# A mixture-of-experts stage with its tokens gathered once into a dense transposed list

## What was changed

The sorted list is kept dense: no padding between experts. A first table gives the token of each dense position; GpSimd gathers the list in 17 pieces of 128 rows, and each piece is transposed and scaled once into one SBUF tile of 2080 columns and 128 of margin. A block is then a range of 128 columns of it: VectorE reads the first column's number from SBUF into a register and copies the range into a ring of four; columns behind the block's own belong to the next expert and are computed in vain. The two weight matrices of an expert are stored side by side and loaded by one transfer of 512 KB into a ring of eight. The first sixteen blocks are written out ahead of the loop, with eight blocks a trip in the loop; the second matmul of a block comes two blocks behind its first. A second table, made in the course of the first eight blocks, gives for each block slot the row of the result (token, and first or second choice); GpSimd scatters a block's real rows there. Behind the loop the results are loaded by plain transfers. The zeroing of the result rows falls away, and the sums of the shared expert and of the second biases move from ahead of the loop to behind it.

The core of the diff; the removed lines of the loop stand in the kernel above.

```diff
-U = 4
-NCOL = (NBLK // U + 2) * U
-NOUT = (NBLK // U + 1) * U + 1
+U = 8
+PEEL = 2
+TABLE_AT = 7
+RING = 4
+NCOL = (NBLK // U + 1) * U
...
+        ring = carve(R3, [[F1 + 4 * D]] * 7)
+        xsr, = carve(R3[:, 7 * (F1 + 4 * D):], [[RING, CAP]])
+        last_slot, hpre, ysb = carve(R5, [[F1 + 4 * D], [RING, 4 * CAP], [U, D]])
+        ring = ring + [last_slot]
+        xg, = carve(R4[:, 2 * NI * D:], [[NCH, D]])
+        xTs, = carve(R2[:, 9664:], [[2 * N + CAP]])
+        ixs = sb("ixs", [128, U], U32)
...
+            def load(j, at):
+                e = sp.value_load(bexp[0:1, at], min_val=0, max_val=E1 - 1)
+                sp.dma_start(ring[j], a["experts_w"][bass.ds(e, 1)].rearrange("o p f -> (o p) f")).then_inc(s[f"w_in{j}"], 16)
+            for j in range(U):
+                load(j, slice(j, j + 1))
...
+            for b in range(U, PEEL * U):
+                sp.wait_ge(s["y_ps"], b + 1)
+                load(b % U, slice(b, b + 1))
+            with sp.Fori(PEEL, n_trips) as it:
                 for j in range(U):
+                    sp.wait_ge(s["y_ps"], it * U + (j + 1))
                     sp.sem_inc(s["sp_rd"], 1)
+                    load(j, bass.ds(it * U + j, 1))
+            sp.wait_ge(s["cmbs"], 1)
+            for q in range(RING):
+                sp.wait_ge(s[f"yr_out{q}"], n_trips * (16 * U // RING))
+                sp.sem_inc(s["sp_rd"], 1)
+            for c, (lo, hi) in enumerate(TAIL):
+                for k in range(2):
+                    for g, end, r in even(lo, hi):
+                        src = yrow_dram[k * N + 128 * g:k * N + 128 * (end - 1) + r].rearrange("(g p) d -> p g d", p=r)
+                        sp.dma_start(yl[0:r, k * NG + g:k * NG + end, :], src).then_inc(s[f"yl_in{c}"], 16)
...
+            for j in range(NJ):
+                r = rows(j % NG)
+                pe.wait_ge(s["tabs_in"], j + 1)
+                last = mm(PS[:, 6, 0:NCH], ohA[0:r, j, :], ohB[0:r, j, 0:NCH], start=j == 0, stop=j == NJ - 1)
+            last.then_inc(s["tab_ps"], 1)
+            keep_warm(1, 7)
...
+            def turn(c):
+                n = min(128, 2 * N - 128 * c)
+                pe.wait_ge(s[f"g_in{c % RING}"], 16 * (c // RING + 1))
+                tr(PS[:, 4 + c % RING, 0:n], xg[0:n, c, :], ident[0:n, 0:n]).then_inc(s["t_ps"], 1)
+            def first(j):
+                for c in range(4):
+                    last = mm(PS[:, j % RING, c * CAP:(c + 1) * CAP], ring[j][:, c * 128:(c + 1) * 128], xsr[:, j % RING, :],
+                              start=True, stop=True)
+                last.then_inc(s["h_ps"], 1)
+            def second(j):
+                for c in range(4):
+                    last = mm(PS[:, 4 + j % RING, 128:256], hs[:, j % RING, c * CAP:(c + 1) * CAP],
+                              ring[j][:, F1 + c * D:F1 + (c + 1) * D], start=c == 0, stop=c == 3)
+                last.then_inc(s["y_ps"], 1)
...
+            turn(0)
+            for b in range(PEEL * U):
+                if b >= RING - 1:
+                    pe.wait_ge(s["ysbs"], b + 2)
+                if b == TABLE_AT:
+                    pe.wait_ge(s["ohps"], NJ)
+                    for j in range(NJ):
+                        r = rows(j % NG)
+                        last = mm(PS[:, 4 + (b + 1) % RING, 256:256 + NCOL], ohP[0:r, j, :], ohQ[0:r, j, :], start=j == 0, stop=j == NJ - 1)
+                    last.then_inc(s["tabp_ps"], 1)
+                if b + 1 < NCH:
+                    turn(b + 1)
+                pe.wait_ge(s[f"w_in{b % U}"], 16 * (b // U + 1))
+                pe.wait_ge(s["xs_w"], b + 1)
+                first(b % U)
+                if b >= 2:
+                    pe.wait_ge(s["hss"], b - 1 + RING)
+                    second((b - 2) % U)
+            with pe.Fori(PEEL, pe_trips) as it:
+                for j in range(U):
+                    pe.wait_ge(s[f"w_in{j}"], it * 16 + 16)
+                    pe.wait_ge(s["xs_w"], it * U + (j + 1))
+                    first(j)
+                    pe.wait_ge(s["hss"], it * U + (j - 1 + RING))
+                    pe.wait_ge(s["ysbs"], it * U + (j - 1))
+                    second((j - 2) % U)
+            pe.wait_ge(s["hss"], pe_trips * U + RING)
+            pe.wait_ge(s["ysbs"], pe_trips * U)
+            second(U - 2)
+            second(U - 1)
             pe.wait_ge(s["cmbs"], 1)
+            pe.wait_ge(s["ysbs"], pe_trips * U + RING - 2)
+            keep_warm(0, 1)
...
+            for g in range(NG):
+                shared_out(g)
...
+                    act.wait_ge(s["hps"], it * U + (j + 1))
+                    squash(j)
+                    k = (j - 2) % U
+                    act.wait_ge(s["y_ps"], it * U + (j - 1 + U))
+                    act.wait_ge(s[f"yr_out{k % RING}"], it * (16 * U // RING) + 16 * ((j - 2 - U) // RING + 1))
+                    nc.scalar.activation(ixs[:, k:k + 1], tabp[:, bass.ds(it * U + (j - 2), 1)], ACT.Copy)
+                    leave(k)
...
+            def one_hot(j, row, block, n, ident_of):
+                v.tensor_scalar(row[:, j, :], iot16[:, :], slot[:, 3, j:j + 1], None, ALU.is_equal)
+                return v.tensor_scalar(block[:, j, 0:n], iot16[:, 0:n], slot[:, 2, j:j + 1], ident_of[:, j:j + 1], ALU.is_equal, ALU.mult)
...
+            for j in range(NJ):
+                one_hot(j, ohA, ohB, NCH, token).then_inc(s["tabs_in"], 1)
+            dve.wait_ge(s["tab_ps"], 1)
+            v.tensor_scalar(tabd[:, :], PS[:, 6, 0:NCH], -1.0, 0.0, ALU.add, ALU.max).then_inc(s["tabs"], 1)
+            places(2)
...
+            def take(c):
+                n = min(128, 2 * N - 128 * c)
+                dve.wait_ge(s["t_ps"], c + 1)
+                v.tensor_scalar(xTs[:, 128 * c:128 * c + n], PS[:, 4 + c % RING, 0:n], col(G1), col(B1), ALU.mult, ALU.add)\
+                    .then_inc(s["t_sb"], 1)
+            def window(j, at):
+                first = dve.value_load(offs[0:1, at], min_val=0, max_val=2 * N - 1)
+                v.tensor_copy(xsr[:, j % RING, :], xTs[:, bass.ds(first, CAP)]).then_inc(s["xs_w"], 1)
+            def biased(j, at):
+                bias = b1blk[:, :, at].to_broadcast([128, 4, CAP])
+                v.tensor_tensor(hpre[:, j % RING, :].rearrange("p (c q) -> p c q", c=4),
+                                PS[:, j % RING, :].rearrange("p (c q) -> p c q", c=4), bias, ALU.add).then_inc(s["hps"], 1)
...
+            def extra(b):
+                if b < 6:
+                    for j in range(3 * b, 3 * b + 3):
+                        one_hot(j, ohP, ohQ, NCOL, signed).then_inc(s["ohps"], 1)
...
+            take(0)
+            dve.wait_ge(s["t_sb"], 1)
+            window(0, slice(0, 1))
+            for b in range(PEEL * U):
+                if b + 1 < NCH:
+                    take(b + 1)
+                    dve.wait_ge(s["t_sb"], b + 2)
+                if b == TABLE_AT:
+                    decode()
+                if b + 1 >= RING:
+                    dve.wait_ge(s["h_ps"], b + 2 - RING)
+                window((b + 1) % U, slice(b + 1, b + 2))
+                extra(b)
+                dve.wait_ge(s["h_ps"], b + 1)
+                if b >= RING:
+                    dve.wait_ge(s["hss"], b + 1)
+                biased(b % U, slice(b, b + 1))
+            with dve.Fori(PEEL, dve_trips) as it:
+                for j in range(U):
+                    dve.wait_ge(s["h_ps"], it * U + (j + 2 - RING))
+                    window((j + 1) % U, bass.ds(it * U + (j + 1), 1))
+                    dve.wait_ge(s["h_ps"], it * U + (j + 1))
+                    dve.wait_ge(s["hss"], it * U + (j + 1))
+                    biased(j, bass.ds(it * U + j, 1))
...
+            for c in range(NCH):
+                n = min(128, 2 * N - 128 * c)
+                if c >= RING:
+                    pool.wait_ge(s[f"g_in{c % RING}"], 16 * (c // RING))
+                pool.indirect_dma_start(out=xg[0:n, c, :], out_offset=None, in_=xrow_dram,
+                                        in_offset=bass.IndirectOffsetOnAxis(ap=tabd[0:n, c:c + 1], axis=0),
+                                        bounds_check=last_x, oob_is_err=False).then_inc(s[f"g_in{c % RING}"], 16)
+            def scatter(j, index):
+                pool.indirect_dma_start(out=yrow_dram, out_offset=bass.IndirectOffsetOnAxis(ap=index, axis=0),
+                                        in_=ysb[:, j, :], in_offset=None,
+                                        bounds_check=last_y, oob_is_err=False).then_inc(s[f"yr_out{j % RING}"], 16)
+            pool.wait_ge(s["tabp"], 1)
+            for b in range(PEEL * U):
+                pool.wait_ge(s["ysbs"], b + 1 + RING)
+                if b >= RING:
+                    pool.wait_ge(s[f"yr_out{b % RING}"], 16 * (b // RING))
+                scatter(b % U, tabp[:, b:b + 1])
+            with pool.Fori(PEEL, pool_trips) as it:
                 for j in range(U):
+                    pool.wait_ge(s["ysbs"], it * U + (j + 1 + RING))
```

(173 more changed lines are left out.)

197 lines of the change are left out of this document (79 added, 118 removed).

## The program it belongs to

```python
h = _ln(x, ln1_g, ln1_b).reshape(T, D)
...
vals, idx = jax.lax.top_k(probs, K)              # K = 2 of E = 64 experts
w = vals / jnp.sum(vals, axis=-1, keepdims=True)
combine = jnp.zeros((T, E), x.dtype).at[jnp.arange(T)[:, None], idx].set(w)
eh = jax.nn.silu(jnp.einsum('td,edf->tef', h, W1) + b1)   # 128 -> 512
eo = jnp.einsum('tef,efd->ted', eh, W2) + b2              # 512 -> 128
moe = jnp.einsum('te,ted->td', combine, eo)
shared = (jax.nn.silu(h @ Ws1 + bs1) @ Ws2 + bs2) * SHARED_SCALE
hmoe = (moe + shared).reshape(B, S, D)
f = _ln(hmoe, ffln_g, ffln_b)
f = jax.nn.silu(f @ Wf1 + bf1) @ Wf2 + bf2
return x + hmoe + f
```

## The kernel as it stood

| what | before |
|---|---|
| time, median of 3 | 314.05 us (313.03 to 314.07) |
| profiled execution, its own time | 316.93 us |
| profiled execution, span | 315.0 us |
| busy, share of the span | PE 88%, PE weight load 75%, DVE 59%, ACT 38%, POOL 47% |
| moved by DMA | 44.66 MB, mean 142 GB/s |
| in 180 to 200 us | DMA engines 98% busy, 313 GB/s, PE busy 19.58 of 20 us |
| in 200 to 220 us | DMA engines 96% busy, 309 GB/s, PE busy 20.00 of 20 us |
| in 220 to 240 us | DMA engines 98% busy, 314 GB/s, PE busy 19.97 of 20 us |
| bias added, L1393 (DVE) | 48 times, 691 ns each |
| transposed tokens scaled, L1384 (DVE) | 49 times, 410 ns each |
| gather of a block, L1573 (POOL) | 51 times, 1026 ns of issue each |
| gather of results, L1605 (POOL) | 18 times, 985 ns of issue each |

### One profiled run, no edit

The page is one execution under the profiler, slowest core; times in us unless marked ns, Lnnn a source line. Parts: engine busy times, 40 slices in busy tenths (PEclk is TensorE's granted clock), DMA queues, the critical chain, the costliest instruction groups (busy, mean ns, idle before and its releaser), DMA issues.

```text
span 315.0 us, 5964 instructions
## 1 busy us (share of the span) xinstructions
PE 277.8 (88%) x1729; PEld 236.2 (75%) x1730; DVE 184.8 (59%) x471; ACT 118.9 (38%) x266; POOL 147.6 (47%) x202
## 2 busy tenths in 40 slices
PE   8959777756998999968999999999999998998746
PEld 8837455545887954655877999999999998887635
DVE  2795797269497345787933555555555556068630
ACT  4343836720754261233211343443434334016431
POOL 0650110999970000495035555555666662477600
PEclk9977977985999999987965999999999999999978
DMA  7999300000000000022272899999999994111010
GB/s 275 403 331 331 96 0 0 2 0 1 0 0 2 0 2 1 0 63 68 73 226 84 229 321 316 297 313 323 323 292 311 305 322 137 42 50 52 27 33 18
DMA packets 40249, 44.66 MB, mean 142 GB/s; under 512 B 4399, under 2 KB 26022, under 8 KB 39978
## 3 DMA queue, kind: packets, MB, share of 16 engines
q1 hardware_dynamic: 30394, 38.03, 37.2%
q10 hardware_dynamic: 7632, 4.29, 4.5%
q0 software_dynamic: 2208, 2.15, 2.6%
HBM read 36.33 MB, written 10.38 MB: 148 GB/s over the span
## 4 chain that ended last, share of the span: by engine, by line
PE 51%; DVE 19%; POOL 10%; issue 9%; DMA 5%; ACT 5%; SPq 1%; POOLq 0%; DVEq 0%; ACTq 0%
PE PS L783 8%; PE PS L761 8%; PE PS L442 6%; POOL R L1605 5%; POOL R L1573 3%; DMA R<-in_L_ffn_W 3%; DVE kern L1234 2%; DMA R<-moe_rows,ixg 2%; PE PS L453 2%; PE PS L717 1%; PE PS L632 1%; PE PS L470 1%; PE PS L821 1%; PE PS L644 1%; PE PS L829 1%
## 5 line engine op out<-in xcount | busy, mean ns | idle before, releaser
L1573 POOL DMA_INDIRECT R<-moe_rows,ixg x51 | 52.3, 1026 | 38.7 <-POOL ixg L1589 23.6
L1024 ACT ACTIVATE R<-R 128x512 f32<-128x512 f32 x48 | 30.3, 630 | 65.2 <-DVE R L1393 65.2
L783 PE MATMUL PS<-R 128*128 128x128 f32 x384 | 53.7, 284 | 1.2 <-DMA R<-in_L_ffn_W 0.6
L1393 DVE TENSOR_TENSOR R<-PS,b1blk 128x512 f32<-128x512 f32 x48 | 33.2, 691 | 36.5 <-PE PS L783 35.1
L761 PE MATMUL PS<-R 128*128 128x128 f32 x392 | 52.7, 278 | 0.8 <-ACT R L1024 0.8
L783 PEld LDWEIGHTS PS<-R 128*128 128x128 f32 x384 | 48.1, 197 | 3.7 <-issue 3.1
L761 PEld LDWEIGHTS PS<-R 128*128 128x128 f32 x392 | 48.6, 195 | 1.0 <-issue 1.0
L442 PE MATMUL PS<-cst 128*128 128x256 f32 x130 | 34.1, 418 | 0.4 <-ACT R L1016 0.4
L442 PEld LDWEIGHTS PS<-cst 128*128 128x128 f32 x130 | 27.1, 211 | 5.2 <-ACT R L1016 0.6
L1384 DVE TENSOR_SCALAR R<-PS,small 128x128 f32<-128x128 f32 x49 | 20.0, 410 | 9.0 <-PE PS L756 2.5
L1605 POOL DMA_INDIRECT R<-moe_out_rows,yix x18 | 17.7, 985 | 12.3 <-DMA moe_out_rows<-R 7.1
(11 more groups left out here) (317 smaller groups left out, 521.5 us busy)
## 6 DMA issues: line engine op xcount, KB each, us to landing
R<-in_L_ffn_W SPq DMA_DIRECT2D x96, 256.0 KB
moe_out_rows<-zeros SPq DMA_DIRECT2D x1, 5440.0 KB, 29.6
moe_out_rows<-R ACTq DMA_DIRECT2D x49, 64.0 KB
R<-in_L_ffn_W SPq DMA_DIRECT2D x2, 1024.0 KB, 11.4
R<-in_patches SPq DMA_DIRECT2D x2, 512.0 KB, 6.4
R<-moe_rows,ixg POOLq DMA_INDIRECT x51
cst<-in_constants SPq DMA_DIRECT2D x1, 725.0 KB, 8.6
moe_rows<-R SPq DMA_DIRECT2D x1, 520.0 KB
```

Source lines behind the costliest of these rows:

```text
L783: last = mm(PS[:, j, c * CAP:(c + 1) * CAP], w1r[:, j, c * 128:(c + 1) * 128], xsr[:, j, :], start=True, stop=True)
L1024: nc.scalar.activation(hs[:, j, :], hpre[:, j, :], ACT.Silu).then_inc(s["hss"], 1)
L1393: v.tensor_tensor(hpre[:, j, :].rearrange("p (c q) -> p c q", c=4), PS[:, j, :].rearrange("p (c q) -> p c q", c=4), bias, ALU.add).then_in ...
L1573: pool.indirect_dma_start(out=xg[:, j, :], out_offset=None, in_=xrow_dram, in_offset=bass.IndirectOffsetOnAxis(ap=ixg[:, j:j + 1], axis=0) ...
```

## Expected

The prediction took the kernel to be bound by the expert loop and the tail behind it. Savings of 4 us in the loop, 2 us ahead of it and 4 us in the tail took 314 to 304 us, range 294 to 314 us.

## On the chip

New time over old: 1.045, so slower.

The kernel became slower: 328.88 us median of 3 runs (326.55 to 331.64) against 314.05 us; ratio 1.045, 95% interval 1.035 to 1.055. The run of 331.64 us was in a slower state and is left out of the ratio. The profiled execution took 326.55 us with a span of 324.4 us.

A forecast was written before the change was run, and what follows sets the result against it.

The forecast's parts named there:

- sixteen blocks at 2.2 us each, 35 us: First sixteen expert blocks, with VectorE's copy, offset read, one-hots and sums added: 2.2 us each, within 95 us for all 48.
- The rival that was named: Expert loop: VectorE's offset read costs 0.75 us, blocks take 2.9 then 2.1 us, 323 us in total; slower had chance 0.12.
- DMA stops setting the pace: Other 32 expert blocks: fewer gathered pieces, only real rows written, loads eight blocks ahead, so 1.87 us a block.
- The loop begins 2 us earlier: Ahead of the loop: one-hots made under the table's matmuls and shared-expert sums moved behind the loop, about 2 us earlier.
- The tail: 4 us forecast: Behind the loop: plain loads replace row gathers, leaving VectorE's 4.4 us a chunk, 13 us for three; 4 us saved.

## Looking back

### Why the prediction was wrong

The change was forecast to save 10 us, to 304 us; it cost 15 us, 328.88 us against 314.05 us. The main cause: in the sixteen blocks that are written out ahead of the loop, each transpose of a gathered piece shares its PSUM bank with an earlier block's result and waits for ScalarE to copy that out, which closes a chain through TensorE, VectorE and ScalarE that goes round once a block. With the transposes in banks of their own the kernel took 310.86 us instead of 328.88 us, and the sixteen blocks 42.0 us instead of 60.8 us. The smaller cause is where VectorE's offset read stands, behind a wait for its own scaling: with the read ahead of that wait as well, the blocks took 34.4 us, against 33.9 us before the change.

Point by point:

- **The step that failed: sixteen blocks at 2.2 us each, 35 us.** They took 60.8 us, 3.8 us each. The prediction named what VectorE would have to do more and gave 2.2 us, without a sum and without a wait of one engine for another, so it treated the engines' work as overlapping. Here no engine could run ahead: the transpose waited for a copy-out that stood behind the last SiLU, and VectorE's preparation for the next block stood ahead of the bias that this SiLU needs. So the durations add up: transpose 0.35, scaling 0.42, read and its gaps 0.75, copy 0.23, one-hots 1.13, bias 0.61, SiLU 0.63, copy-out 0.17 us and 0.1 us of gaps make the 4.4 us of a block with one-hots. VectorE itself was busy 30.9 of 60.8 us. The bank has its wait for a reason: the Trainium skill (PSUM — Partial Sum Buffer, "PSUM bank collisions raise a hardware error") says that two engines may not be in one bank on the same partitions at once, even at different columns. The code keeps to this by that wait; no run here shows what happens otherwise.

- **The rival that was named: the offset read at 0.75 us a block, 323 us.** The size was right (0.75 us between scaling and copy), the place was not, and that its time came near the measured one is luck. It gave 2.9 us to each of the first sixteen blocks, which took 3.8 us, and 2.1 us to the others. The others took 1.79 us with the same read in every one, since there the read goes on while the bias is added, and the copy (L1426) begins 0.16 us behind the bias (L1431):

```profile
250.55 0.69 DVE L1431 TENSOR_TENSOR R<-PS,b1blk 128x512 f32<-128x512 f32 x1 [0.70 <-PE PS L758]
251.40 0.23 DVE L1426 COPY R<-R 128x128 f32 x1 [0.16 <-issue]
```

  In the sixteen blocks the read counted because it stood behind a wait for VectorE's own scaling: with the same reads moved ahead of the scaling the kernel took 319.54 us instead of 328.88 us, and with none at all 318.41 us. So the reads' place is the smaller part of the loss, 9 us, and the bank the larger, 18 us. The Trainium skill (DMA: Bandwidth & Descriptors, "Latency and other measured facts") gives some 600 ns as the least that a `tensor_load` takes; the trace does not agree: the load itself, the first piece of a read, takes 0.30 us, and with the register arithmetic behind it 0.67 us pass to the end of the last piece.

- **DMA stops setting the pace; 1.87 us a block in the loop: right in size, half right in its reason.** Blocks 16 to 46 took 55.38 / 31 = 1.79 us each, which is two groups of matmuls at 0.89 us and nothing else. This gave 6.2 us, and the DMA engines fell from 95% to 80% busy. But DMA had not set most of the pace before: the same blocks took 61.55 / 31 = 1.99 us each, and one that waited for nothing took 1.89 us of TensorE's own work, a transpose (L756) and two groups. Here is one, from its transpose to the next block's first matmuls, in the timeline before the change:

```profile
216.23 0.27 PE L756 MATMUL PS<-cst,R 128*128 128x128 f32 x1
216.34 1.06 PE L783 MATMUL PS<-R 128*128 128x128 f32 x8
...
218.23 1.06 PE L783 MATMUL PS<-R 128*128 128x128 f32 x8
```

  Of the 0.20 us saved in a block, 0.10 us is the transpose, which left the loop, and 0.10 us the waits and gaps.

- **The loop begins 2 us earlier: 3.4 us, but not for the reason given.** The one-hots were to hide under the table's matmuls. The 36 small ones took from 149.54 to 156.07 us, 6.5 us, where the three large operations before took 3.3 us, and the first gather took 5.8 us among the weight loads of the first eight blocks. From the sum of the routing one-hots to block 0 the new kernel took 24.8 us and the old one 22.5 us. The gain came from further ahead: that sum was formed at 140.49 us instead of 146.14 us. Of these 5.7 us, 3.3 are there before the last layer norm's statistics. The other 2.3 us go with GpSimd, which was filling index tables and zeros until 136.36 us before the change and begins that layer norm at 130.95 us after it. Which removed piece of work did how much was not tried.

- **The tail: 4 us forecast, 8.0 us found from the start of block 47 on.** The forecast of 9.4 us to the first combine and 13 us from there to the fourth held: 8.7 and 13.3 us. The term left out was the last chunk, 16.2 us from its combine to the end instead of 20.0 us. Of these 3.8 us, 1.0 us went in the combine itself (2.73 to 1.75 us) and some 2.8 us in two groups of feed-forward matmuls (4.00 to 2.10 us and 4.05 to 3.10 us), at a higher granted clock. The timeline of VectorE after the change (the first chunk's combine, its last statistic, the fourth's combine):

```profile
294.84 1.26 DVE L1511 SCALAR_TENSOR_TENSOR R<-R,wts 128x128 f32<-128x128 f32 x4
...
299.09 0.16 DVE L1540 SCALAR_TENSOR_TENSOR nw<-mv,nw 128x2 f32<-128x2 f32 x1
...
308.17 1.75 DVE L1511 SCALAR_TENSOR_TENSOR R<-R,wts 128x128 f32<-128x128 f32 x6
```

With the transposes in banks of their own and the read ahead of the scaling the kernel took 302.66 us in one run, with 316.09 us for the kernel before beside it. So the forecast change was within reach, and the sum lacked a look at who waits for whom across the three engines. That this lands near 304 us is in part luck: the tail gave more than its term, from a chunk that the sum left out.

### What to carry to other kernels

When work is moved into a pipeline of several engines, don't compare the engines' sums: follow one item's chain through the engines' queues and see whether it closes on the next item; if it does, its whole length is the price of an item. Look for the closing link in shared buffers too, here a PSUM bank with two users, and check that a reordering doesn't open one chain and close another. Put a register read ahead of the waits that it doesn't need.

### What the runs showed of the hardware

The same register read costs 0.75 us between two operations of VectorE when it stands behind a wait for VectorE's own last result, and next to nothing when the queue reaches it while the engine works. In the loop the copy behind a read begins 0.16 us after the operation ahead of it; in the sixteen blocks, with all reads kept but moved, 8.9 of the 10.0 us came back that leaving them out gave.

TensorE's granted clock in the last chunk: before the change TensorE did nothing for 4.6 us, then 0.6 us of transposes, and the chunk's first eight feed-forward matmuls took 4.00 us at a granted clock of 0.50, that is 1.2 GHz; after the change TensorE still worked on the chunk ahead until just before the transposes, the granted clock was 1.00, that is 2.4 GHz, and the same eight matmuls took 2.10 us.
